# Moving VectorE's table work, its last norm and the drain steps at the seam of attention and the second expert layer

### Which function is being tuned?

```python
x = x + 0.5 * ffn(layernorm(x))      # 8 experts, each token goes to the argmax of its gate logits
x = x + attention(layernorm(x))      # 16 heads of 8, causal window of 32
x = x + 0.5 * ffn(layernorm(x))      # the same expert weights

def ffn(x):                          # d_ff = 512
    top = argmax(x @ gate_w.T + gate_b + expert_bias)
    for e in range(8):
        y = relu(x @ w1[e] + b1[e]) @ w2[e] + b2[e]
        out = out + (top == e) * y
```

### Which lines change?

- DVE, step 14: the first part's table work was one block at the end of the step, after the norm of batch 13. Now `half_tiles` stands ahead of that norm, and `segment_ends`, `segment_of_tile` and `tile_table` stand in step 15 behind the row maximum.
- DVE, step 15: the norm of batch 14 stands ahead of the transpose into PT.
- DVE, step 16: its norm (batch 15) follows the step at once, ahead of the first tile's bias and relu.
- DVE, ACT and PE: pieces of the drain stand about half a tile earlier; the table of the rest is split over more places.
- Pads of the second layer: SP stores four of the eight blocks, ACT's queue the other four, one in each of the tiles 5 to 8.

```diff
             def store_pads(L):
-                for e in range(EXPERTS):
+                for e in range(EXPERTS // 2 if L else EXPERTS):
...
             def drain(j, half):            # ACT
-                if (j, half) == (0, 1):
+                if (j, half) == (0, 0):
                     straight_step(step, BATCH)
-                if (j, half) == (1, 1):
+                if (j, half) == (1, 0):
                     straight_step(step, BATCH + 1)
-                if (j, half) == (3, 0):
+                if (j, half) == (2, 1):
                     straight_step(step, BATCH + 2)
+                if half and 0 <= j - PAD_TILE < EXPERTS // 2:
+                    act.wait_ge(pads_known, 2)
+                    e = EXPERTS // 2 + j - PAD_TILE
+                    row = act.value_load(pad_row[1][0:1, e:e + 1], min_val=0, max_val=(SPARE - 1) * P)
+                    act.dma_start(xs_d[1][bass.ds(row, P), :], pads[:]).then_inc(pads_stored[1], 16)
...
             def step(b, s, have):          # DVE
                 step_but_norm(b, s, have)
-                if have(-1):
-                    normalise(b - 1)
                 if b == COUNT_STEP:
                     half_tiles(1)
-                    segment_ends(1)
-                    segment_of_tile(1)
-                    tile_table(1)
+                if have(-1) and b != BATCH - 1:
+                    normalise(b - 1)
             def step_but_norm(b, s, have):
...
                         last = tile_statistics((b + 4) * 2 + t, 4 * s + t)
+                if b == COUNT_STEP + 1:
+                    segment_ends(1)
+                    segment_of_tile(1)
+                    tile_table(1)
...
                     route_onehot(choice)
+                if b == BATCH - 1:
+                    normalise(b - 1)
                 if have(0):
                     turn(b, s)
...
-            straight_step(step_but_norm, BATCH)
+            straight_step(step, BATCH)
             def drain(j, half):            # DVE
-                if (j, half) == (0, 0):
-                    normalise(BATCH - 1)
-                if (j, half) == (1, 0):
+                if (j, half) == (0, 1):
                     straight_step(step, BATCH + 1)
-                if (j, half) == (2, 1):
+                if (j, half) == (2, 0):
                     straight_step(step, BATCH + 2)
-                if (j, half) == (3, 1):
+                if (j, half) == (3, 0):
                     straight_step(step, BATCH + 3)
-                if (j, half) == (4, 1):
+                if (j, half) == (4, 0):
                     dve.wait_ge(counted, 4)
                     route_own(1, GROUPS - 1, O_B, RANK_AT)
                     route_slot(1, GROUPS - 1)
                     read_all(1, O_B, COUNT_AT)
                     all_tiles(1)
-                if (j, half) == (5, 0):
+                if (j, half) == (4, 1):
                     segment_ends(3)
                 if (j, half) == (5, 1):
                     segment_of_tile(3)
                 if (j, half) == (6, 1):
                     tile_table(3)
-                if (j, half) == (7, 0):
+                if (j, half) == (7, 1):
                     read_table(3, O_B, TABLE_IN_O)
...
             def drain(j, half):            # PE
                 if (j, half) == (-1, 1):
                     straight_step(step_products, BATCH)
+                    straight_step(step_weigh, BATCH)
                 if (j, half) == (0, 0):
-                    straight_step(step_weigh, BATCH)
+                    straight_step(step_turns, BATCH)
                 if (j, half) == (0, 1):
-                    straight_step(step_turns, BATCH)
+                    straight_step(step_products, BATCH + 1)
                 if (j, half) == (1, 0):
-                    straight_step(step_products, BATCH + 1)
-                if (j, half) == (1, 1):
                     straight_step(step_turns, BATCH + 1)
+                if (j, half) == (2, 0):
+                    straight_step(step_products, BATCH + 2)
                 if (j, half) == (2, 1):
-                    straight_step(step_products, BATCH + 2)
+                    straight_step(step_turns, BATCH + 2)
                 if (j, half) == (3, 0):
-                    straight_step(step_turns, BATCH + 2)
-                if (j, half) == (3, 1):
                     straight_step(step_products, BATCH + 3)
-                if (j, half) == (4, 1):
+                if (j, half) == (4, 0):
                     pe.wait_ge(gl_done, AHEAD + GATES0 + BATCH)
                     rank(1, GROUPS - 1, O_B, RANK_AT)
                     count(TILES, O_B, COUNT_AT)
-                if (j, half) == (7, 0):
+                if (j, half) == (7, 1):
                     turn_table(3, O_B, TABLE_IN_O)
...
+PAD_TILE = 5
```

### What does the profiler show before the change?

How to read it: one execution, slowest core, us unless ns; L and a number is a source line. 1 busy time by engine, 2 the same in 40 slices (tenths; PEclk the granted TensorE clock), 3 DMA queues, 4 the chain that set the end, 5 groups by cost and what they waited for, 6 DMA issues and landing times.

```text
span 387.5 us, 16746 instructions
## 1 busy us (share of the span) xinstructions
PE 328.1 (85%) x6226; PEld 302.6 (78%) x6226; DVE 282.7 (73%) x944; ACT 249.1 (64%) x579; POOL 264.7 (68%) x300
## 2 busy tenths in 40 slices
PE   0845869999999988889888898889749998999995
PEld 0744769999999876778777787778638987999995
DVE  4755368877778568778878787777884788877773
ACT  3607226777777689778777787768422545777773
POOL 8477778755556877755788888876726767755555
PEclk9999999999999999999999999999965999999998
DMA  7999474555350030000010101010115234655200
GB/s 204 345 341 264 155 214 136 160 155 136 110 158 23 11 110 6 4 5 3 5 58 3 60 3 58 5 48 16 45 44 135 75 113 146 171 154 133 66 19 10
DMA packets 33697, 37.86 MB, mean 98 GB/s; under 512 B 5549, under 2 KB 28210, under 8 KB 33616
## 3 DMA queue, kind: packets, MB, share of 16 engines
q1 hardware_dynamic: 27184, 23.64, 22.1%
q0 software_dynamic: 5568, 12.73, 9.4%
q10 hardware_dynamic: 864, 0.42, 0.5%
HBM read 20.06 MB, written 17.63 MB: 97 GB/s over the span
## 4 chain that ended last, share of the span: by engine, by line
PE 68%; ACT 10%; DVE 8%; issue 8%; POOL 4%; DMA 1%; DVEq 1%; POOLq 0%; ACTq 0%
PE PS L1211 63%; ACT QH L669 4%; POOL sorted_x L492 2%; PE PS L1260 2%; ACT OT L696 2%; PE PS L1216 2%; ACT ROWS L605 2%; POOL rstd L509 1%; DMA ROWS<-in_L_attn_x 1%; PE PS L1307 1%; ACT VB L704 1%; ACT E L684 1%; PE PS L1361 1%; DVE hT L970 1%; ACT E L678 0%
## 5 line engine op out<-in xcount | busy, mean ns | idle before, releaser
L1211 PE MATMUL PS<-xT,w1s 128*128 128x128 f32 x624 | 86.4, 282 | 2.5 <-DVE w1s L951 1.6
L492 POOL DMA_INDIRECT sorted_x<-ROWS,slot x64 | 64.5, 1008 | 29.6 <-issue 16.2
L1211 PE MATMUL PS<-w2s,hT 128*128 128x128 f32 x624 | 83.1, 276 | 1.9 <-DVE xs L987 1.8
L1211 PEld LDWEIGHTS PS<-xT,w1s 128*128 128x128 f32 x624 | 78.6, 197 | 4.9 <-ACT xT L620 2.2
L1211 PEld LDWEIGHTS PS<-w2s,hT 128*128 128x128 f32 x624 | 76.0, 192 | 2.8 <-ACT w2s L634 1.5
L627 ACT ACTIVATE hT<-PS,B 128x128 f32<-128x128 f32 x156 | 49.1, 364 | 36.3 <-PE PS L1211 36.2
L970 DVE TENSOR_SCALAR hT<-PS,B 128x128 f32<-128x128 f32 x156 | 47.6, 346 | 19.4 <-PE PS L1211 17.8
L499 POOL DMA_INDIRECT y_by_token<-xs x39 | 38.5, 987 | 26.9 <-DVE xs L987 22.9
L499 POOL DMA_INDIRECT out_x<-xs x39 | 38.7, 991 | 25.8 <-DVE xs L987 20.0
L528 POOL TENSOR_TENSOR PU<-PT,C 128x1024 f32<-128x1024 f32 x16 | 32.4, 2023 | 27.2 <-DVE PT L1023 27.2
L634 ACT ACTIVATE w2s<-W 128x512 f32 x78 | 49.1, 629 | 0.1
(11 more groups left out here) (121 smaller groups left out, 666.0 us busy)
## 6 DMA issues: line engine op xcount, KB each, us to landing
xs<-sorted_x SPq DMA_DIRECT2D x78, 130.0 KB, 2.2
sorted_x<-pads SPq DMA_DIRECT2D x16, 130.0 KB, 1.9
ROWS<-in_L_attn_x SPq DMA_DIRECT2D x8, 256.0 KB, 6.6
W<-in_L_ffn_w SPq DMA_DIRECT2D x1, 2048.0 KB, 8.2
ROWS<-y_by_token SPq DMA_DIRECT2D x8, 256.0 KB, 3.8
sorted_x<-pads SPq DMA_DIRECT2D x2, 910.0 KB, 18.1
sorted_x<-ROWS,slot POOLq DMA_INDIRECT x64, 2.8
y_by_token<-xs POOLq DMA_INDIRECT x39, 2.5
```

Source lines behind the costliest of these rows:

```text
L492: pool.indirect_dma_start(out=xs_d[L], out_offset=bass.IndirectOffsetOnAxis(ap=slot[L][:, t:t + 1], axis=0), in_=ROWS[:, t, :], in_offset= ...
L1211: return nc.tensor.matmul(*a, skip_group_check=True, **k)
```

### What were the times without the change?

| | before |
|---|---|
| median of 3 runs | 391.11 us (388.92 to 392.1) |
| profiled execution, its own time | 389.29 us |
| its span | 387.5 us |
| busy PE / DVE / ACT / POOL | 328.1 / 282.7 / 249.1 / 264.7 us |
| share of PE in the chain that ended last | 68% |
| mean granted PE clock | 0.975 |

### What was expected?

VectorE was taken to hold the longer end at the seam, TensorE to be nearly full after it. A seam loss of 1.3 us against 1.5 us returned in the drain gave about 0.2 us gained: 390.9 us, range 387.8 to 394.0.

### Did it help?

Change in run time: +0.85%.

The changed kernel takes 394.63 us (median of 13 runs, 392.04 to 397.29) against 391.24 us of the kernel before in the same runs: the ratio is 1.0085, 95% interval 1.0056 to 1.0115. It is slower by 0.9%. The profiled execution took 392.24 us with a span of 390.4 us.

What follows compares the result with a forecast made beforehand.

Steps and rivals of the forecast that it cites:

- The pads: Second layer's pad stores on two queues: claimed hidden, since no product of the later tiles waits for them; no cost.
- The tables over two steps: Table work across steps 14 and 15: 0.6 us more waiting for GpSimd, 1.0 us for TensorE, a 1.6 us loss.
- The last norm ahead of the transpose: Seam, last norm moved ahead of the transpose of 1.25 us: claimed to give 1.2 us back.
- Weighing before the first tile's products: Seam, weighing moved ahead: claimed to uncover a wait that those products had filled, an estimated 0.9 us loss.
- The drain: Stretches after 305 us, TensorE idle 2.5 us: pieces half a tile forward and split table work return 1.5 us.
- The way out that the prediction named: Seam idle time shrinks, TensorE's clock does not fall to 0.5 there: 386 us; chance of over 1% faster 0.15.
- the seam: Between attention stage and second expert stage, VectorE and TensorE handing work over in turn: claimed to lose about 1.3 us.
- The sum: Whole kernel, all terms together: about 0.2 us gained, nothing that shows; chance of a time within 1% 0.71.

### Why was the prediction wrong?

**The main cause of the slowdown is the split of the pads over two queues, in the way that it was placed.** ACT's four stores stand one in each of the tiles 5 to 8, and ACT reaches tile 8 at 327.8 us. SP may not load tile 13, the first of the second layer's second part, until the last store has landed, so its load goes out at 331.76 us, 16.4 us after the counts are known in place of 12.9, and TensorE stands idle 1.66 us before tile 13. With the same four stores two to a tile in the tiles 5 and 6, and nothing else altered, the kernel took 390.83 us (ratio to the kernel before 0.9997, interval 0.9970 to 1.0024) where the change as it is took 395.68 us on the same chip (1.0117, 1.0082 to 1.0151). With all eight on SP it took 391.35 us, and the split alone made the kernel before slower (ratio 1.0032, 1.0005 to 1.0060; medians 390.95 and 392.63 us).

Point by point:

- **The pads, the step that failed.** The prediction put the stores on two queues at nothing: they are hidden, since no product of the later tiles waits for them. In the kernel before nothing did wait, but it was close. There the load of tile 13 went out at 328.45 us, TensorE turned a tile every 1.9 us without a pause, and its turn of tile 13 came at 331.04 us. A load takes 2.1 us from issue to landing (2.09 us in the chain of the changed kernel), so by an estimate from these rows the slack was about half a microsecond. In the changed drain the counts are copied 1.1 us earlier against the tiles, so the slack is about 1.6 us (with all stores on SP the load went out at 329.16 us and the turn came at 332.82 us). One store a tile made the last store 2.5 us later (327.8 us against 325.3) and the load 3.5 us later after the counts (16.4 us against 12.9), some 1.9 us more than the slack; 1.66 us of it stand as idle time in TensorE's timeline. In the traces, from the copy of the counts to the end, that costs 2.0 us (73.2 us against 71.2).
- **The tables over two steps.** The prediction priced this at 1.6 us: 0.6 more waiting for GpSimd's multiply and 1.0 for TensorE's turn of the table and gate product, which would stand in VectorE's way. Measured from VectorE's transpose of step 14 to its residual of batch 13: 11.69 us in all four traces with the moved tables, 10.16 or 10.17 in all four without, so 1.52 us. The sum is right, the parts are not, and that they met is luck. VectorE ends the table 10.16 us after the transpose (at 286.69 us), as early as it came to the residual before (10.17), so the longer wait for GpSimd's multiply (the blocked operation took 1.8 us too long, 2.15 against 0.34, where it had been 1.4, 1.50 against 0.13) left nothing: other waits fell away, as one of 0.50 us ahead of the row maximum of step 15. The whole loss is the 1.53 us that VectorE then waits for TensorE, where 1.0 was forecast. Of it 1.1 to 1.3 us are left at the copy of the last counts (40.0 and 40.2 us with the moved tables against 38.9 without, where the clock returned late; 38.9 against 37.6 where it returned early, though not equally early: the granted clock of 295 to 300 us was 0.74 and 0.79 against 1.00). Putting the tables back gave 0.3% with the pads split and 0.6% with them on SP, by the middles of ratios whose intervals overlap.
- **The last norm ahead of the transpose.** Priced at 1.2 us; from the residual to the norm's reciprocal it is 3.68 us after and 4.87 before, 1.19 us less. Right.
- **Weighing before the first tile's products.** Priced at 0.9 us of uncovered wait; TensorE idles 0.74 us there. Right in kind and nearly in size.
- **The drain, the second miss.** Priced at a gain of 1.5 us of the 2.5 that TensorE idled between 305 and 330 us. It idled 2.38 us after: a gain of 0.1. The table work was spread, but VectorE has the same amount of it between the same tiles; the whole stretch from counts to finished table even takes 8.6 us where it took 7.2. With table work and stores put back, so that norm, weighing and drain alone are left, the kernel took 390.32 us, ratio 0.9975, an interval that touches 1.
- **The way out that the prediction named,** a seam so short that TensorE's clock does not fall to 0.50, did not come: the clock was 0.50 from 290 to 295 us in the changed kernel too.
- **The sum.** By these rows the seam and the drain without the split lose about 0.9 us, an estimate (1.5 less 1.2, plus 0.7, less 0.1), where 0.2 us of gain were forecast. The two kernels that had them without the late stores came out at ratios 1.0032 and 0.9997, within the forecast of no change. The measured 394.63 us lie 0.6 us outside the range: with the 1.4 us that the drain did not return they would have lain inside, so it took both misses, and the stores, set at nothing, are the larger.

What stays open is the exact price of the late stores. The traces show 2.0 us, while the times of the runs differ by 1.3 us (the split alone, by its ratio) to 4.85 us (medians, one store a tile against two, on the same chip). One trace shows a way in which the price can grow: with the first part's table work put back into one block the wait was 2.06 us, TensorE's granted clock then fell to its lower level for over 3 us, and the end came 1.6 us later still. But the mean granted clock, which is on record for every execution, does not account for the 4.85 us: the changed kernel's two slowest on that chip (396.78 and 396.87 us) had 0.970, and with two stores a tile the executions with 0.971 took 389.92 to 390.39 us. The changed kernel's profiled executions, with waits of 1.66 and 1.80 us and a clock of 1.00 behind them, were among its fastest; of its slower ones, up to 397 us, no trace exists, and why they lose more than 2.0 us is not shown.

### What carries over to other kernels?

A transfer that nothing waits for has a slack, and it is a number: take the load's issue time, add its landing time, and compare it with when the consumer gets there, before calling it hidden. When work is handed to a second queue to finish sooner, look at when the last piece is issued, not at how many pieces each queue has: a busy engine's queue issues only where its program passes, so pieces laid out one to a tile finish at the pace of the tiles, and two to a tile cost nothing that showed here. And table work moved into an engine's waits must not carry a round trip to another engine behind it: the block that was early and in one piece had its round trip covered.

### What did the runs show of the hardware?

- Issuing from ACT cost ACT 0.84 to 0.95 us a store between two of its activations, though the issue itself shows 0.36 to 0.38 us; SP issued one in 1.2 us (eight in 8.93 us). A second issuing engine finished later, not sooner. The Trainium skill, page "DMA: Bandwidth & Descriptors", section "Issuing engines are not separate DMA queues", says that issuing from several engines saves only the time that a sequencer needs to initiate the transfers; here even that was lost, since the sequencer had its own work in between.
- TensorE's clock of 0.50 at the seam came back at different times in traces of nearly the same programs: the granted clock of 295 to 300 us was 0.50 in five of the eight, 0.74 and 0.79 in the changed kernel's two, and 1.00 in one. By the time to the copy of the counts an early return is worth 1.2 to 1.3 us (38.85 against 40.0 and 40.2 with the moved tables; 37.60 against 38.92 without), as much as the tables cost. One trace of each kernel would have hidden or doubled that cost.
- A wait of 2.06 us on TensorE, which had been busy without a pause from 322 us to the wait's start at 331.2, was followed by a fall of the clock from 1.00 to 0.50, its lower level (0.53 and 0.62 in the two stretches of 2 us from 334 us on); waits of 1.54 to 1.80 us in three other traces, behind stretches as busy, were not. It is one trace; that the length of the wait decided it is not shown.
